# Setup and first tiles of an attention and tree-mixing kernel in another order

## What was changed

The identities move to second place in the queue, and the first two rows of x ahead of W_V; three more quarters of x are issued before V's moves, and the loop over the first context's tiles waits for five quarters of x and not for all eight. V's matmuls are split by context: one half ahead of the first tile's transposes, one behind them. W_O's maximum is taken before V's, so that the two exchange their places (2 and 3) and PSUM rooms. The keys' halves go ahead of the first q; V's bias and maximum follow behind the first q, V's scale stands in the first step of tile 0 and V's halves in its steps 1 and 2. The first eight gate matmuls move from ahead of tile 0 to behind its first scores, and the other gates wait for W_O's scale.

```diff
@@ -207,7 +207,7 @@
         def max_room(n):
-            return (bank[:, 7, 0:256], bank[:, 5, 0:256], bank[:, 3, 0:256], bank[:, 1, GS:GS + 160],
+            return (bank[:, 7, 0:256], bank[:, 5, 0:256], bank[:, 5, 0:256], bank[:, 3, 0:256],
                     bank[:, 0, GS:GS + 160], bank[:, 7, 0:256])[n]
@@ -261,22 +261,23 @@
...
         def _(sp):
             sp.dma_start(cT[:], chunked(ctxT)).then_inc(cT_in, 16)
+            sp.dma_start(ident16[:], eye16).then_inc(consts_set, 16)
+            sp.dma_start(ident[:], eye).then_inc(consts_set, 16)
             for m in range(KC):
...
             sp.dma_start(wq_f[:], chunked(W_Q)).then_inc(wq_in, 16)
+            sp.dma_start(xs[:, 0:2 * D], x_v[0, :, 0:2 * D]).then_inc(x_first_in, 16)
             sp.dma_start(wv_f[:], chunked(W_V)).then_inc(wv_in, 16)
-            sp.dma_start(xs[:, 0:2 * D], x_v[0, :, 0:2 * D]).then_inc(x_first_in, 16)
             sp.dma_start(bv_r, b_V.partition_broadcast(S)).then_inc(bv_in, 16)
             sp.dma_start(oc[:], ones_cols).then_inc(bv_in, 16)
-            sp.dma_start(ident16[:], eye16).then_inc(consts_set, 16)
-            sp.dma_start(ident[:], eye).then_inc(consts_set, 16)
             sp.dma_start(xs[:, 2 * D:XQ * D], x_v[0, :, 2 * D:XQ * D]).then_inc(x_in[0], 16)
...
             sp.dma_start(rt_f[:], chunked(routersT)).then_inc(rt_in, 16)
-            sp.dma_start(xs[:, XQ * D:2 * XQ * D], x_v[1]).then_inc(x_in[1], 16)
+            for q in range(1, TPB // XQ + 1):
+                sp.dma_start(xs[:, q * XQ * D:(q + 1) * XQ * D], x_v[q]).then_inc(x_in[q], 16)
@@ -294,11 +295,14 @@
...
                         s0 += n
-            for q in range(2, NQ):
+            for q in range(1, TPB // XQ + 1):
+                sp.wait_ge(x_in[q], 16)
+                sp.sem_inc(x_here, 1)
+            for q in range(TPB // XQ + 1, NQ):
                 sp.dma_start(xs[:, q * XQ * D:(q + 1) * XQ * D], x_v[q]).then_inc(x_in[q], 16)
...
             sp.dma_start(lf_f[:], chunked(leafvT)).then_inc(lf_in, 16)
-            for q in range(1, NQ):
+            for q in range(TPB // XQ + 1, NQ):
                 sp.wait_ge(x_in[q], 16)
@@ -350,12 +354,16 @@
...
-            pe.wait_ge(wv_in, 16)
-            for b in range(B):
-                for k in range(KC):
+            def values_mm(b, ks):
+                pe.wait_ge(wv_in, 16)
+                for k in ks:
                     mm = nc.tensor.matmul(bank[0:S, 2 + b, :], cT[:, k, b * S:(b + 1) * S], wv_f[:, k, :],
                                           start=(k == 0), stop=(k == KC - 1))
-            mm.then_inc(v_mm, 1)
+                if ks[-1] == KC - 1:
+                    mm.then_inc(v_mm, 1)
+            values_mm(0, range(KC))
@@ -373,10 +381,10 @@
...
                 wait(pe, sub_done, n - 1)
-                if isinstance(i, int) and (i, g) in ((0, 1), (TPB, 0)):
-                    max_rows(3 + i // TPB, (WO_, G_)[i // TPB], max_room(3 + i // TPB))
-                if isinstance(i, int) and (i, g) in ((0, 3), (TPB, 2)):
-                    max_to_all(3 + i // TPB, (WO_, G_)[i // TPB], max_room(3 + i // TPB))
+                if isinstance(i, int) and (i, g) == (TPB, 0):
+                    max_rows(4, G_, max_room(4))
+                if isinstance(i, int) and (i, g) == (TPB, 2):
+                    max_to_all(4, G_, max_room(4))
                 for a, w in PASSES:
@@ -458,11 +466,6 @@
...
             def body(i, par, b, b_before):
-                if isinstance(i, int) and i == 0:
-                    pe.wait_ge(kf_done, 1)
-                    max_rows(2, V_, max_room(2))
-                    gates([0])
-                    max_to_all(2, V_, max_room(2))
                 if isinstance(i, int) and i == NT:
@@ -490,8 +493,13 @@
...
                         if isinstance(i, int) and i == 0 and g == 0:
                             pe.wait_ge(kf_done, 1)
-                            pe.wait_ge(vf_done, 1)
                         scores(i, g, par, b)
+                        if isinstance(i, int) and (i, g) == (0, 0):
+                            max_to_all(2, WO_, max_room(2))
+                            gates([0])
+                            max_rows(3, V_, max_room(3))
+                        if isinstance(i, int) and (i, g) == (0, 1):
+                            max_to_all(3, V_, max_room(3))
                     if g == 0 and has(i, -1):
@@ -505,12 +513,15 @@
...
                     if g < 2 and isinstance(i, int) and i == 0:
+                        pe.wait_ge(scale_set[WO_], 1)
                         gates([[1, 2], [3]][g])
...
                         if has(i, 1):
                             x_T(i + 1, 1 - par)
+                        if isinstance(i, int) and i == -1:
+                            values_mm(1, range(KC))
                     if g == 1 and has(i, 1):
@@ -524,6 +535,8 @@
...
                         if has(i, -1):
                             ctx_T(i - 1, 1)
+                    if isinstance(i, int) and (i, g) == (-1, 3):
+                        max_rows(2, WO_, max_room(2))
                     if g in (1, 2) and isinstance(i, int) and i == NT - 1:
@@ -663,15 +676,20 @@
...
             step(absmax(6, bq_c[:]))
-            dve.wait_ge(wq_in, 16)
-            step(absmax(WQ_, wq_f[:].rearrange("p c s -> p (c s)")))
-            larger(WQ_, 6)
-            dve.wait_ge(kf_done, 1)
-            absmax(K_, kf[:].rearrange("p c s -> p (c s)")).then_inc(absmax_done, 1)
-            row_of_maxes(0, WQ_)
-            scale_of(0, WQ_)
-            row_of_maxes(1, K_)
-            nc.vector.tensor_scalar(bq_c[:], bq_c[:], sc[:, WQ_:WQ_ + 1], None, ALU.mult).then_inc(bq_scaled, 1)
+            def first_scales():
+                dve.wait_ge(wq_in, 16)
+                step(absmax(WQ_, wq_f[:].rearrange("p c s -> p (c s)")))
+                larger(WQ_, 6)
+                dve.wait_ge(kf_done, 1)
+                absmax(K_, kf[:].rearrange("p c s -> p (c s)")).then_inc(absmax_done, 1)
+                row_of_maxes(0, WQ_)
+                stats(0)
+                scale_of(0, WQ_)
+                row_of_maxes(1, K_)
+                aggregate(0)
+                nc.vector.tensor_scalar(bq_c[:], bq_c[:], sc[:, WQ_:WQ_ + 1], None, ALU.mult).then_inc(bq_scaled, 1)
@@ -698,14 +716,16 @@
...
                 dve.wait_ge(bv_in, 16 * 2)
-                dve.wait_ge(v_mm, 1)
+                dve.wait_ge(v_mm, B)
                 nc.vector.tensor_tensor(vf[:], bank[0:S, 2:4, :], bv_r.unsqueeze(1).to_broadcast([S, B, D]),
...
             def values_scale():
-                scale_of(2, V_)
+                scale_of(3, V_)
+                nc.vector.scalar_tensor_tensor(dq[:, DQ_OUT:DQ_OUT + 1], ar[:, V_:V_ + 1], 1.0,
+                                               ar[:, WO_:WO_ + 1], ALU.mult, ALU.mult)
@@ -717,9 +737,7 @@
...
             def output_weights_scale():
-                scale_of(3, WO_)
-                nc.vector.scalar_tensor_tensor(dq[:, DQ_OUT:DQ_OUT + 1], ar[:, V_:V_ + 1], 1.0,
-                                               ar[:, WO_:WO_ + 1], ALU.mult, ALU.mult)
+                scale_of(2, WO_)
@@ -734,12 +752,12 @@
...
-            def stats(i):
+            def stats(i, b=0):
...
                 else:
-                    wait(dve, x_here, x_quarter(i))
+                    wait(dve, x_here, x_quarter(i, b))
                 wait(dve, rstd_done, i)
@@ -749,8 +767,8 @@
...
-            def x_quarter(i):
-                return i // XQ + 1 if isinstance(i, int) else NQ
+            def x_quarter(i, b):
+                return i // XQ + 1 if isinstance(i, int) else (TPB // XQ + 1, NQ)[b]
@@ -816,32 +834,25 @@
             def body(i, par, b, b_before):
                 if isinstance(i, int) and i == -2:
+                    first_scales()
                     keys_scale()
                     query_weights_low([0, 1])
+                    normalise(0)
+                    query_weights_low([2, 3])
+                    keys_low(0)
+                    return
                 for g in range(NG):
-                    if isinstance(i, int) and i == -2 and g == 2:
-                        query_weights_low([2])
-                    if isinstance(i, int) and i == -2 and g == 3:
-                        query_weights_low([3])
-                    if isinstance(i, int) and (i, g) == (-1, 3):
-                        row_of_maxes(2, V_)
+                    if isinstance(i, int) and (i, g) == (-1, 2):
                         output_weights_max()
...
                         q_high(i + 1, 1 - par, 0)
-                    if isinstance(i, int) and i == -1 and g == 3:
-                        keys_low(0)
-                        normalise(i + 2)
-                        values_scale()
-                        values_low(0)
+                    if isinstance(i, int) and i == 0 and g in (1, 2):
+                        values_low(g - 1)
                     if has(i, 0):
                         row_max(i, g)
```

(23 more changed lines are left out.)

## The computation

```python
# x: (2, 2048, 512), ctx: (2, 77, 512), 16 heads of 32, all float32
xn = (x - mean(x)) / sqrt(var(x) + 1e-5)             # per row
Q, K, V = xn @ W_Q + b_Q, ctx @ W_K + b_K, ctx @ W_V + b_V
x = x + softmax(Q K^T / sqrt(32)) V @ W_O + b_O      # by heads
xn = (x - mean(x)) / sqrt(var(x) + 1e-5)
gate = sigmoid((xn @ Wq^T) @ routers^T)              # 255 nodes of a tree of depth 8
leaf_prob = ...                                      # products along the 256 paths
x = x + (leaf_prob @ leaf_values) @ Wout^T + Wout_b
```

## Baseline

| | before |
|---|---|
| time, median of 3 runs | 566.27 us (566.12 to 568.61) |
| profiled execution: time, span | 567.18 us, 565.2 us |
| granted TensorE clock, mean | 0.958 |
| busy PE, DVE, ACT, POOL | 496.4, 479.0, 337.6, 300.5 us |
| chain that ended last | PE 49%, DVE 30%, issue 11%, ACT 5%, DMA 2% |

### Its profile

The page is one execution under the profiler, slowest core; times in us unless marked ns, Lnnn a source line. Parts: engine busy times, 40 slices in busy tenths (PEclk is TensorE's granted clock), DMA queues, the critical chain, the costliest instruction groups (busy, mean ns, idle before and its releaser), DMA issues.

```text
span 565.2 us, 15849 instructions
## 1 busy us (share of the span) xinstructions
PE 496.4 (88%) x5426; PEld 372.8 (66%) x5426; DVE 479.0 (85%) x1033; ACT 337.6 (60%) x610; POOL 300.5 (53%) x405
## 2 busy tenths in 40 slices
PE   4669699999999999999999999999968778667796
PEld 4257577877877887777787788786645455544562
DVE  2476798989989889999998998999488999999985
ACT  1235566656656666666665666666666766566662
POOL 5214566455455555555545555555676757566550
PEclk9789699999999999999999999999997898997999
DMA  8904920000000000000000000000000101011013
GB/s 286 347 3 95 415 73 2 0 0 0 0 0 0 0 0 0 2 2 2 0 0 0 0 0 0 0 0 2 2 1 1 75 39 75 37 66 45 37 74 150
DMA packets 16244, 25.90 MB, mean 46 GB/s; under 512 B 6283, under 2 KB 9995, under 8 KB 15320
## 3 DMA queue, kind: packets, MB, share of 16 engines
q1 hardware_dynamic: 15928, 25.53, 12.5%
q10 hardware_dynamic: 288, 0.00, 0.0%
HBM read 16.83 MB, written 8.39 MB: 45 GB/s over the span
## 4 chain that ended last, share of the span: by engine, by line
PE 49%; DVE 30%; issue 11%; ACT 5%; DMA 2%; DVEq 1%; SPq 1%; POOL 1%; ACTq 0%; POOLq 0%
PE bank L430 15%; DVE wv_f L953 11%; PE bank L455 7%; PE bank L394 6%; PE bank L406 5%; PE bank L381 5%; DVE cT L802 4%; DVE df L774 3%; ACT pr L1028 3%; DVE st L919 2%; PE bank L419 2%; DVE wk_f L935 2%; PE bank L604 2%; DMA ident<-in_eye 2%; PE bank L576 2%
## 5 line engine op out<-in xcount | busy, mean ns | idle before, releaser
L1028 ACT ACTIVATE pr<-df,dq 128x308 f32<-128x308 f32 x128 | 70.7, 553 | 74.2 <-DVE df L774 74.1
L430 PE MATMUL bank<-xT,wq_s 128*128 128x128 f16 x1536 | 102.3, 220 | 1.8 <-ACT xT L1022 1.7
L455 PE MATMUL bank<-wo_s,v_room 128*128 128x512 f16 x384 | 93.2, 379 | 1.2 <-ACT v_room L1045 1.1
L430 PEld LDWEIGHTS bank<-xT,wq_s 128*128 128x128 f16 x1536 | 89.3, 98 | 2.4 <-ACT xT L1022 1.3
L953 DVE TENSOR_TENSOR wv_f<-wv_f 128x8 f32<-128x8 f32 (+6 forms) x112 | 81.7, 729 | 3.9
L1214 POOL TENSOR_TENSOR cxh<-cx,cxh 128x256 f16<-128x256 f32 x64 | 43.2, 675 | 65.7 <-ACT cxh L1040 65.6
L381 PE MATMUL bank<-kd,qT 128*128 128x308 f16 x384 | 72.4, 298 | 4.5 <-DVE kd L694 3.9
L1034 ACT ACTIVATE pT<-bank 103x384 f16<-103x384 f32 x128 | 62.8, 491 | 21.6 <-PE bank L394 15.5
L394 PE MATMUL bank<-ident,pr 128*103 128x128 f32 x384 | 65.4, 280 | 10.9 <-ACT pr L1028 10.7
L604 PE MATMUL bank<-lv_s,v_room 128*128 128x512 f16 x192 | 51.3, 424 | 24.9 <-DVE wk_f L935 23.2
L780 DVE TENSOR_TENSOR pT<-bank,pT 103x384 f16<-103x384 f32 x128 | 69.4, 542 | 4.3 <-ACT pT L1034 4.1
(11 more groups left out here) (106 smaller groups left out, 881.7 us busy)
## 6 DMA issues: line engine op xcount, KB each, us to landing
out_x<-wk_f SPq DMA_DIRECT2D x15, 512.0 KB, 2.6
xs<-in_x SPq DMA_DIRECT2D x7, 1024.0 KB, 10.9
wk_f<-in_W_K SPq DMA_DIRECT2D x4, 256.0 KB, 4.7
wq_f<-in_W_Q SPq DMA_DIRECT2D x1, 1024.0 KB, 7.9
wv_f<-in_W_V SPq DMA_DIRECT2D x1, 1024.0 KB, 9.5
xs<-in_x SPq DMA_DIRECT2D x2, 512.0 KB, 10.4
wo_f<-in_W_O SPq DMA_DIRECT2D x1, 1024.0 KB, 12.4
fq_f<-in_Wq SPq DMA_DIRECT2D x1, 1024.0 KB, 12.1
```

What stands on the lines that cost most here:

```text
L430: mm = nc.tensor.matmul(qw_bank[:, m * P:(m + 1) * P], wq_s[:, w, k, m * P:(m + 1) * P], xT[:, 0, at:at + P], start=(n == k == 0), stop=(n ...
L455: mm = nc.tensor.matmul(qw_bank, cxT[:, at:at + P], wo_s[:, w, k, :], start=(k == a == w == 0), stop=(k == KC - 1 and w == 1))
L1028: nc.scalar.activation(pr[:, g % 2, 0:GS], df[:, g % 2, :], ACT.Exp, scale=dq[:, DQ_EXP:DQ_EXP + 1]).then_inc(exp_done, 1)
```

## Timing with the edit

New time over old: 1.0046, so close to no change.

The changed kernel takes 570.68 us (median of 20 runs, 567.39 to 572.75) against 567.57 us for the kernel before (20 runs, 566.12 to 570.92): a ratio of 1.0046, 95% interval 1.003 to 1.0063, or 2.6 us slower by that ratio (the two medians differ by 3.1 us). The profiled execution took 570.91 us, with a span of 568.9 us (before 567.18 and 565.2) and the same mean granted clock, 0.958.

A forecast was written before the change was run, and what follows sets the result against it. The prediction took a chain across engines to bound the kernel up to the first tile; scores 6 us earlier, pv 0.5 to 1 us later and about 0.5 us less vector work summed to near nothing: 566.3 us, range 562.6 to 568.8.

The forecast's parts named there:

- The first scores come 6 us earlier, near 33: Before tile 0: earlier identities and shortened waits start the first scores at about 33 against 39.09, 6 us earlier.
- V's moves then begin near 44 and pv near 51: Tile 0: V's moves begin near 44 against 41.56; pv comes near 51, 0.5 to 1 us later than before.
- The prediction's own terms: From scores at 33 to V's moves: scores 0.95, eight gates 1.89, sixteen about 3.8, transposes through V's halves about 3.5.
- The sum behind pv is near nothing: Whole kernel: the early gain ends in a wait for V, so the sum is near nothing, 566.3 us.
- About 0.5 us of W_O's scale work leaves VectorE behind the q bias: Behind the first pv and q bias: about 0.5 us of W_O's scale work leaves the vector engine.
- The early loads of x touch no wait: Queue: loading x early only moves transfers that no wait ended on; no size given.
- The strongest other side: Gates begin earlier and moves issue faster: pv starts at 47, kernel takes 562.8 us; chance of faster 0.25.

## Looking back

### Why the prediction was wrong

The first product of the scores with V is called pv here. It needs V's two halves, which twelve small DMAs bring to their place (V's moves) once V's scale is known; behind it on TensorE stand 24 query matmuls, whose end releases the next tile's q bias on VectorE.

The main cause of the slowdown: the new order takes V's scale only after 24 gate matmuls and the second scores, so V's twelve moves begin late (43.11 us against 41.56). TensorE stands idle for 5.34 us ahead of the first pv, and comes out of it at half its clock. The wait eats the whole early gain of 7.1 us at the first scores, and the low clock and what follows from it make the loss. In the two traces the lag is 0.32 us at pv, 1.76 at the second tile's q bias, 1.62 at the second context's keys, 1.96 at the third q bias and 2.57 at the fourth, and stays there. With V's scale moved ahead of sixteen of the gates, and nothing else, the changed kernel became 4.4 us faster by the quotient of the ratios (ratio to the kernel before 0.9968, 0.9944 to 0.9993, where the changed kernel has 1.0046). With the wait left as it is, but TensorE kept at work in it by matmuls that are thrown away, it became 2.4 us faster (1.0004, 0.9984 to 1.0024), nearly the whole measured loss of 2.6 us. Each of the two gains is uncertain by about 1.6 us.

Of the 4.4 us between the forecast of 566.3 us and the measured 570.68 us, 1.3 us lie in the base: the forecast stood on the median of three runs, 566.27 us, and that of twenty is 567.57. The other 3.1 us are the difference of the two kernels' medians. As a ratio, 1.0046, the change is just within the half per cent of no change to which the prediction gave 0.62; the absolute time is above the top of its range, 568.8.

- **The first scores come 6 us earlier, near 33.** Right in kind and a little small: they began at 31.97 against 39.09, 7.1 us earlier. The identities are a gain by themselves: with them alone moved up in the kernel before, it took 0.9946 of its time (0.9922 to 0.9971), 3.1 us less.
- **V's moves then begin near 44 and pv near 51.** Right in the mechanism: the early gain ends in a wait for V, 5.34 us in the trace with the moves as releaser. The times, 43.11 and 50.73 against 41.56 and 50.41 before, fit in part by luck. The prediction's own terms add up to 43.1 for the moves and not to 44, and two of them were off in opposite ways: the scores came 1.0 us earlier than its 33, and the first eight gates took 3.59 us in place of 1.89, at a granted clock of 0.50.
- **The sum behind pv is near nothing.** This step failed. The prediction set a pv 0.5 to 1 us late against 0.5 us of saved VectorE work. It took the wait as time in which nothing happens, and costed what follows it at the old lengths. The granted clock was 1.00 over 44 to 46 us, 0.97 over 46 to 50, with no matmul in it, and 0.50 over 50 to 56; the 24 query matmuls behind pv took 2.75 us and not 1.50, pv itself 0.66 and not 0.44. So pv started 0.32 us late and the next q bias 1.76 us late. The Trainium skill's page "TensorE: Matmul & The Clock Gate", section "Part 1: The HAM clock gate", says that the engine's clock is halved while it is idle and given back by sustained work; the trace agrees, 1.00 before the wait and 0.50 behind it. The trace of the kernel before had shown the effect already: behind TensorE's wait of 3.89 us ahead of the first scores its sixteen gates took 5.67 us, and in the changed kernel, at the higher clock, 3.62 us. This is that stretch (start:end, length, busy time of each engine with its instructions, granted clock, DMA share, GB/s):

```profile
40.00:44.00 4.00, 4.00 (x11) 3.19 (x10) 3.00 (x5) 1.85 (x4) 2.23 (x3) 0.50 0.10 10
```

  The prediction knew of that low clock, since it priced the sixteen gates without it, but it did not ask whether the new wait would bring it back.
- **About 0.5 us of W_O's scale work leaves VectorE behind the q bias.** Mis-sized. From that q bias to the second context's keys VectorE took 3.48 us before (52.23 to 55.71) and 3.34 us after (53.99 to 57.33): only 0.14 us less. The three operations that left had stood beside GpSimd's operation on q's low half; without them the second cast of q started during that operation and took 0.59 us (55.31, GpSimd at work from 55.09) and not 0.29.
- **Nothing was put down for the way from there to the even loop.** The lag was 1.62 us at the second context's keys, and 1.96 and 2.57 at the next two q biases. The first step goes with the clock again: three transposes at 69.51, still 1.62 us behind, took 0.84 us, where before at 67.89 they took 0.50. The second goes with a collision between VectorE and GpSimd. In the kernel before the cast of q started 0.04 us ahead of GpSimd's operation on W_O and took 0.29 us:

```profile
70.99 0.29 DVE L809 CAST qT<-cT 128x256 f16<-128x256 f32 x1
71.03 1.27 POOL L1188 TENSOR_TENSOR wo_s<-wo_f,wo_s 128x512 f16<-128x512 f32 x1 [0.95 <-ACT wo_s L1051]
```

  In the changed kernel it started 0.27 us behind it and took 1.03 us:

```profile
72.68 1.16 POOL L1204 TENSOR_TENSOR wo_s<-wo_f,wo_s 128x512 f16<-128x512 f32 x1 [0.95 <-ACT wo_s L1066]
72.95 1.03 DVE L827 CAST qT<-cT 128x256 f16<-128x256 f32 x1
```

  The Trainium skill's page "SBUF — State Buffer", section "Who interferes with whom", says that GpSimd and VectorE, when VectorE is in a mode that uses both of its ports, as a cast can be, share a pair of ports, and that whichever issues first holds it for its whole instruction and blocks the other. These rows agree roughly: the cast ends 0.14 us behind GpSimd's operation. No run isolates this part, so that it costs the 0.61 us is not shown. Where the cast came first (the kernel before, and the changed one with TensorE kept busy) the fourth q bias followed the third by 11.00 us; where it came second (the changed kernel 11.61, with V's scale early 11.39, with the loads of x put back 11.71, the kernel before with the identities alone moved 11.78) by 0.4 to 0.8 us more.
- **The early loads of x touch no wait.** Right, as far as it can be told: with the loads and waits for x put back the kernel took 1.0031 (1.0005 to 1.0057) of the time before, which can't be told from the changed kernel's 1.0046 (1.003 to 1.0063), and pv still waited 5.36 us.
- **The strongest other side was a faster kernel,** with pv near 47. The time left the range at the other end. A pv before 47 was seen only with the identities moved in the kernel before and V left in its old place (46.35); with V's scale where the change puts it, no traced run had pv before 50.

### What to carry to other kernels

When work is put ahead of a chain that ends in small DMAs, follow the chain to the landing: here a scale, two halves and six moves took 9.6 us from the scale (41.14) to pv (50.73), and starting the scale 3.6 us earlier was worth 4.4 us. A gain on TensorE that ends in a wait can cost more than it saves when the clock falls in the wait, as it did here; price the work behind a wait at the lower level too, and see what the sum then says. Try the parts of a reordering by themselves: two lines of this one were worth 3.1 us, and the rest cost 5.7. Measure the base with as many runs as the result: three runs put it 1.3 us too low here, half of the effect.

### What the runs showed of the hardware

A wait of 5.34 us on TensorE was followed by a granted clock of 0.50 and a wait of 2.80 us, in the kernel with V's scale early, by a clock of 1.00, as that kernel's stretches show:

```profile
46.00:50.00 4.00, 1.20 (x26) 1.17 (x26) 1.27 (x4) 1.04 (x2) 0.74 (x2) 1.00 0.31 31
50.00:53.00 3.00, 2.13 (x30) 1.64 (x27) 2.29 (x6) 0.49 (x1) 0.99 (x2) 1.00 0.38 41
```

The length of the wait alone does not tell what the clock will do. In the changed kernel a wait of only 1.91 us, ahead of the first scores at 31.97, was also followed by a clock of 0.50, over 33 to 36 us, and the eight gates behind it took 3.59 us (32.80). With V's scale early the program is the same up to there, and the same wait of 1.91 us was followed by 1.00; the eight gates took 1.99 us:

```profile
33.64 1.99 PE L374 MATMUL bank<-rt_f,fq_f 128*128 128x255 f32 x8
```

What decides between the two isn't shown. Matmuls on data that nobody needs (18 of them, 4.04 us) kept the clock at 1.00 where the changed kernel had its wait of 5.34 us. SyncE needed 0.77 to 1.04 us to issue each of V's moves of 12.5 to 38.5 KB, so that twelve take 10.7 us in every run, and the last of the first six landed 2.99 us after its issue began.
